# Ten elementwise operations of the Hypot stage on GpSimd in place of DVE

**Profile.** The page is one execution under the profiler, slowest core; times in us unless marked ns, Lnnn a source line. Parts: engine busy times, 40 slices in busy tenths (PEclk is TensorE's granted clock), DMA queues, the critical chain, the costliest instruction groups (busy, mean ns, idle before and its releaser), DMA issues.

```text
span 179.2 us, 1982 instructions; the slowest of 8 cores (176.3 to 179.2 us)
## 1 busy us (share of the span) xinstructions
PE 144.9 (81%) x626; PEld 100.1 (56%) x626; DVE 143.7 (80%) x309; ACT 111.6 (62%) x211; POOL 9.7 (5%) x18
## 2 busy tenths in 40 slices
PE   0069999999999996998459889978697999819880
PEld 0045555555565553564246679857485688716680
DVE  0288899999999999999997994598398357997672
ACT  2300799498967979986934845374266479970560
POOL 0000000000000000000003000000000026630000
PEclk9999999999999999999957999999999699996998
DMA  5899970000000000000000000000000000000004
GB/s 126 203 308 362 311 165 0 0 5 0 0 0 2 0 0 0 0 4 0 2 0 0 0 0 4 0 0 0 0 5 2 0 0 0 0 0 0 4 0 118
DMA packets 4062, 7.25 MB, mean 40 GB/s; under 512 B 850, under 2 KB 2516, under 8 KB 4052
## 3 DMA queue, kind: packets, MB, share of 16 engines
q1 hardware_dynamic: 3748, 6.80, 13.4%
q10 hardware_dynamic: 304, 0.33, 0.6%
HBM read 6.60 MB, written 0.53 MB: 40 GB/s over the span
## 4 chain that ended last, share of the span: by engine, by line
PE 50%; DVE 27%; ACT 9%; issue 6%; DMA 5%; SPq 0%; DVEq 0%
PE psum L1335 20%; PE psum L1350 11%; DVE arena L406 7%; DMA img<-x 5%; DVE arena L403 3%; ACT arena L1169 3%; PE psum L1615 2%; PE psum L1639 2%; ACT arena L1166 2%; PE psum L1405 2%; PE psum L1493 2%; DVE red L549 2%; DVE token L714 2%; ACT arena L1181 1%; PE psum L1569 1%
## 5 line engine op out<-in xcount | busy, mean ns | idle before, releaser
L403 DVE TENSOR_TENSOR arena<-arena 128x768 f32<-128x768 f32 (+2 forms) x38 | 27.6, 744 | 0.9 <-ACT arena L1000 0.6
L1335 PE MATMUL psum<-img,cst 128*128 128x512 f32 (+1 forms) x32 | 13.1, 535 | 10.4 <-DMA img<-x 10.4
L1350 PE MATMUL psum<-arena,nident 128*128 128x512 f32 (+1 forms) x48 | 18.4, 498 | 1.2 <-DVE arena L406 1.2
L406 DVE SCALAR_TENSOR_TENSOR arena<-arena 128x768 f32<-128x768 int16 (+8 forms) x25 | 19.0, 788 | 0.3 <-ACT arena L1013 0.3
L1405 PE MATMUL psum<-cst 128*128 128x256 f32 x52 | 13.9, 421 | 4.3 <-DVE arena L406 4.3
L1615 PE MATMUL psum<-arena,w1q 128*128 128x257 f32 x64 | 15.7, 410 | 0.4 <-DVE arena L755 0.4
L1335 PEld LDWEIGHTS psum<-img,cst 128*128 128x128 f32 x32 | 6.4, 206 | 15.2 <-issue 14.7
L1615 PEld LDWEIGHTS psum<-arena,w1q 128*128 128x128 f32 x64 | 13.2, 208 | 2.8 <-issue 0.6
L406 DVE SCALAR_TENSOR_TENSOR arena<-img 128x768 f32<-128x768 f32 x8 | 7.6, 955 | 8.8 <-DMA img<-x 8.3
L1405 PEld LDWEIGHTS psum<-cst 128*128 128x128 f32 x52 | 10.6, 210 | 6.7 <-DVE arena L406 4.7
L406 DVE SCALAR_TENSOR_TENSOR arena<-psum,cw,arena 128x256 f32<-128x256 f32 x20 | 9.2, 480 | 5.9 <-ACT arena L1166 3.4
(11 more groups left out here) (221 smaller groups left out, 332.9 us busy)
## 6 DMA issues: line engine op xcount, KB each, us to landing
stage<-w SPq DMA_DIRECT2D x2, 1024.0 KB, 16.4
img<-x SPq DMA_DIRECT2D x4, 387.0 KB, 8.0
img<-x SPq DMA_DIRECT2D x1, 774.0 KB, 11.1
win<-w_in SPq DMA_DIRECT2D x1, 768.0 KB, 17.9
cst<-const SPq DMA_DIRECT2D x1, 715.5 KB, 12.9
wout<-w_out SPq DMA_DIRECT2D x1, 256.0 KB, 10.4
out<-out SPq DMA_DIRECT2D x2, 128.0 KB
out<-out ACTq DMA_DIRECT2D x2, 128.0 KB
```

Of the source, the lines that this page charges most:

```text
L403: return v.tensor_tensor(o, a, b, op)
L406: return v.scalar_tensor_tensor(out=o, in0=a, scalar=s, in1=b, op0=op0, op1=op1)
L1335: ins = mm(dst, weight[:, :], src[:, a:b, :], start=start, stop=stop)
L1350: ins = mm(dst, weight[:, :], src[:, first - a:last - a, :], start=start, stop=stop, skip_group_check=more)
```

**Old kernel.**

| what | value |
|---|---|
| time, median of 3 runs (range) | 181.0 us (180.59 to 181.72) |
| the profiled execution: time / span | 180.95 us / 179.2 us |
| TensorE busy | 144.9 us (81%) |
| DVE busy | 143.7 us (80%), 309 instructions |
| ScalarE busy | 111.6 us (62%) |
| GpSimd busy | 9.7 us (5%), 18 instructions |
| chain that ended last, by engine | TensorE 50%, DVE 27%, ScalarE 9% |

**Reference program.**

```python
Ix, Iy = depthwise Sobel filters of x            # x: (16, 3, 256, 256) fp32
h = jnp.sum(jnp.hypot(Ix, Iy), axis=1)           # 16 x 256 tokens of 256
h = concatenate([cls_tok, h], axis=1)            # 257 tokens
h = h + attention(layernorm(h))                  # 27 queries: tokens of greatest norm
h = h + quantized_ffn(layernorm(h))
```

**Patch.** The scaled maximum of the first four pieces (maximum times reciprocal) and both channel sums of rows 0, 1 and 2 are issued by GpSimd, ahead of its other work. DVE keeps the scaled maximum of the last piece and the sums of row 3. The semaphores are split, so that each is raised by one engine. The other operations keep their order.

```diff
-            def scaled_maximum(i):
+            def last_scaled_maximum(i):
                 wait_older(fractions, i)
                 dve.wait_ge(recips, i + 1)
-                tt(of_pair(scaled, i), of_row(mx, i), of_pair(recip, i), ALU.mult).then_inc(scaleds, 1)
+                tt(of_pair(scaled, i), of_row(mx, i), of_pair(recip, i), ALU.mult).then_inc(scaled_last, 1)
...
             def fraction(i):
                 dve.wait_ge(quotients, i + 1)
-                dve.wait_ge(scaleds, i + 1)
+                if i < 4:
+                    dve.wait_ge(scaleds, i + 1)
+                else:
+                    dve.wait_ge(scaled_last, 1)
                 stt(of_pair(rest, i), of_pair(scaled, i), -2.0, of_pair(rest, i), ALU.add, ALU.mult).then_inc(fractions, 1)
...
             integer(0)
-            scaled_maximum(0)
             high_product(0)
...
             minimum(1)
-            scaled_maximum(1)
             integer(1)
...
             rest_of_both(1)
-            scaled_maximum(2)
             rest_divided(1)
...
             rest_divided(2)
-            scaled_maximum(3)
             fraction(2)
...
-            scaled_maximum(4)
+            last_scaled_maximum(4)
...
             root_twice(2)
-            first_two(0)
             cross_product(4)
-            all_three(0)
             magnitude(1)
-            first_two(1)
             root_last(2)
-            all_three(1)
             root_step(3)
             root_twice(3)
             magnitude(2)
             root_step(4)
-            first_two(2)
             root_twice(4)
             root_last(3)
-            all_three(2)
             root_last(4)
...
         @block.gpsimd
         def _(pool):
+            def scaled_maximum(i):
+                if OLDER[i] is not None:
+                    pool.wait_ge(fractions, OLDER[i] + 1)
+                pool.wait_ge(recips, i + 1)
+                nc.gpsimd.tensor_tensor(of_pair(scaled, i), of_row(mx, i), of_pair(recip, i), ALU.mult).then_inc(scaleds, 1)
+
+            for i in range(4):
+                scaled_maximum(i)
+            for r in range(3):
+                pool.wait_ge(magnitudes_out, r + 1)
+                nc.gpsimd.tensor_tensor(h5[:, r], seed[:, r, 0], seed[:, r, 1], ALU.add).then_inc(first_sums, 1)
+                pool.wait_ge(first_sums, r + 1)
+                nc.gpsimd.tensor_tensor(h5[:, r], h5[:, r], seed[:, r, 2], ALU.add).then_inc(h_ready, 1)
             pool.wait_ge(sd_ready, 1)
```

More of the change, by code:

```diff
@@ L271, in tower_kernel @@
         hi_pieces = sem("hi_pieces"); lo_pieces = sem("lo_pieces"); hi_products = sem("hi_products"); lo_products = sem("lo_products")
-        scaleds = sem("scaleds"); quot = sem("quot"); quot_16_ready = sem("quot_16_ready")
+        scaleds = sem("scaleds"); scaled_last = sem("scaled_last"); quot = sem("quot"); quot_16_ready = sem("quot_16_ready")
         first_rests = sem("first_rests"); rests = sem("rests"); quotients = sem("quotients"); fractions = sem("fractions")
@@ L278, in tower_kernel @@
         last_psum = sem("last_psum"); last_parts = sem("last_parts"); root_psum = sem("root_psum")
-        magnitudes_out = sem("magnitudes_out"); first_sums = sem("first_sums"); h_ready = sem("h_ready")
+        magnitudes_out = sem("magnitudes_out"); first_sums = sem("first_sums"); last_sum = sem("last_sum"); h_ready = sem("h_ready")
         wabs = sem("wabs"); wsum = sem("wsum"); wscale_ready = sem("wscale_ready")
@@ L536, in first_two @@
             def first_two(r):
-                dve.wait_ge(magnitudes_out, r + 1)
-                tt(h5[:, r], seed[:, r, 0], seed[:, r, 1], ALU.add).then_inc(first_sums, 1)
+                dve.wait_ge(magnitudes_out, 4)
+                tt(h5[:, r], seed[:, r, 0], seed[:, r, 1], ALU.add).then_inc(last_sum, 1)
             def all_three(r):
-                dve.wait_ge(magnitudes_out, r + 1 if r < 3 else len(PIECES))
-                dve.wait_ge(first_sums, r + 1)
+                dve.wait_ge(magnitudes_out, len(PIECES))
+                dve.wait_ge(last_sum, 1)
                 tt(h5[:, r], h5[:, r], seed[:, r, 2], ALU.add).then_inc(h_ready, 1)
```

**Outcome.** Slower: a run takes 1.3% more time than it did.

With the ten operations on GpSimd the kernel takes 183.37 us (median of 4 runs, 182.99 to 183.63) beside 180.8 us before (180.31 to 181.72): 1.34% slower by the ratio of the means, 1.0134, with a 95% interval of 1.0088 to 1.018 (the medians differ by 2.6 us). It is outside the predicted range, and slower where a little faster was predicted.

What follows compares the result with a forecast made beforehand. From 24 to 88 us TensorE and DVE were taken as both nearly full, DVE savings counting only where TensorE waits. 181.0 - 0.1 - 0.34 gave about 180.5 us, with 8 in 10 between 179.3 and 181.6 us.

Steps and rivals of the forecast that it cites:

- What DVE's relief is worth: 24 to 88 us: 5.25 us taken off DVE counts only where TensorE waits for it, leaving 0.1 and 0.34 us.
- cross product of piece 1: DVE operation needing the TensorE group that ends at 52.82 us; the first three products' 2.6 us turn into a wait there.
- cross product of piece 2: DVE operation after the fourth product, starting at 61.98 us right behind a TensorE group ending at 61.87 us; about 0.1 us gained.
- the first sum of row 2: DVE sum at 83.38 us, ahead of the doubling for which TensorE waits 0.51 us; moving it gains 0.34 us.
- What GpSimd's work costs DVE: GpSimd was idle here and each product is needed several microseconds later; no cost to DVE in the sum.
- an extreme, 186.7 us: DVE stands still during all 10.9 us of GpSimd against 5.25 us returned; slower by over 1% had chance 0.1.
- GpSimd's price: The ten operations moved to GpSimd: 0.64 us for 256 elements, so an estimated 10.9 us for the same work.

**Why the prediction missed.**

The prediction said 180.5 us, within 1% of before; it was 183.37 us.

**What DVE's relief is worth: right in the whole, with luck in the parts.** The prediction said that of 5.25 us saved on DVE only 0.44 us reach the end, because TensorE is as full as DVE, and the saved time turns into waits for it. With the ten operations left out on both engines the Hypot stage took 63.00 us instead of 63.49 us, 0.49 us less, and DVE waited 1.31 us for TensorE at the very cross product of piece 1 that the prediction had named. But 0.3 us of the gain were there by the cross product of piece 2, where the prediction had put about 0.1 us, and only some 0.2 us came behind it, where it had put 0.34 us for the first sum of row 2; that these two errors cancel is luck.

**What GpSimd's work costs DVE: wrong, and the step that failed.** The prediction set this to nothing in its sum: GpSimd "was idle here". It gave the possibility that the engines hinder each other only as an extreme, 186.7 us, with a chance of 0.1 for any time slower by over 1%. In the changed kernel DVE stood each time it had an operation with two SBUF inputs to start while GpSimd ran one that reads SBUF, and most of DVE's operations in this stretch are of this kind. The main cause of the loss is these holds: under the four products the runs of DVE took 4.32, 2.39, 4.31 and 2.90 us, and the same runs without GpSimd 2.82, 0.96, 2.69 and 1.94 us, so 1.50 + 1.43 + 1.62 + 0.96 = 5.5 us of standing. The four moved products had taken 3.2 us of DVE. That DVE was held and not merely fed late is shown by the kernel before with four unused products on GpSimd added: every DVE operation in its old place, and 188.54 us. That the reads are at fault is shown by memsets in the place of these products: 180.41 us beside 180.43 us.

**How that becomes 3.3 us.** Counted from the first integer quotient, the cross product of piece 2 came after 37.53 us with the ten operations left out, after 37.83 us before and after 40.55 us with the change. So 3.0 of the 5.5 us got through to it against the kernel that leaves the work out; most of the other 2.5 us filled waits for TensorE that DVE would have had (the three longest are 0.59, 1.31 and 0.18 us). Against before that is 2.7 us. With the products moved alone the stage was 2.75 us longer, with the sums moved alone 0.58 us, with both 3.30 us.

**The sums: the gain did not come.** The prediction gave 0.34 us for the first sum of row 2, which left DVE just ahead of a doubling that TensorE waits for. The doubling itself was then held by that sum on GpSimd, 0.72 instead of 0.42 us, and the fraction of the last piece by a sum of row 0, 0.89 instead of 0.41 us.

**GpSimd's price: too low.** The estimate was 10.9 us for ten operations. The four products took 8.6 us and the six sums 4.6 us, 13.1 us in all; one and the same product took 1.94 to 2.59 us, the longest where a DVE operation with two SBUF inputs had started 0.05 us ahead of it. Every product came in time, so the longer price cost nothing as a delay; but it lengthened the holds, which end when GpSimd's operation does.

**The sign could be read before.** The quantized stage of the kernel before already runs additions of GpSimd under DVE. In the timeline of that stretch, these are the rows of both engines around two of DVE's additions.

```profile
153.38 1.23 POOL L1321 TENSOR_TENSOR arena<-arena 128x256 f32<-128x256 f32 x2 [0.88 <-DVE arena L406]
...
154.48 0.43 DVE L403 TENSOR_TENSOR arena<-arena 128x256 f32<-128x256 f32 x1
...
155.50 1.41 POOL L1321 TENSOR_TENSOR arena<-arena 128x256 f32<-128x256 f32 x2 [0.90 <-DVE arena L406]
155.92 0.68 DVE L762 TENSOR_REDUCE arena<-arena 128x256 f32<-128x512 f32 x1
156.64 0.56 DVE L403 TENSOR_TENSOR arena<-arena 128x256 f32<-128x256 f32 x1
```

The addition at 156.64 us took 0.56 instead of some 0.42 us, and ended at 157.20: 0.29 us after GpSimd's end at 156.91 us. The reduction at 155.92 us, with one input, ran under GpSimd in its normal time (0.69 us where GpSimd was idle). Read as a third slower now and then, this looks harmless; read by its end, it says that the operation stood until GpSimd was through, and GpSimd's products in the Hypot stage are about three times as long as these additions.

**Why the time grew by 2.6 us and the stage by 3.3 us.** Behind the Hypot stage a core needs about 52.0 to 52.4 us up to the quantized stage and 37.5 to 38.3 us from there, or 1.5 to 1.9 us more in either where the granted clock was lower for a while. On the slowest core of the kernel before, the first 5 us of the quantized stage had a mean granted clock of 0.66, so in part 1.2 instead of 2.4 GHz, on another core of the same execution 1.00; these two needed 39.23 and 37.51 us to the end. In the profiled executions five of eight cores of the kernel before had one such loss, and with the change one of eight. The kernel without the ten operations had none, which would account for its time falling by more than its stage; with the products moved alone two cores of eight had one, and the slowest had it in both places. Whether the change brings this about, or chance, stays open; it was not isolated.

**What to carry to other kernels.**

GpSimd is no free second DVE: while it read SBUF, a DVE operation with two SBUF inputs waited for the end of GpSimd's operation, and one GpSimd product of 768 elements (1.94 to 2.59 us) cost DVE 1.4 to 1.6 us where the same product on DVE cost 0.87 us. So set against what DVE saves a hold of up to the length of each GpSimd operation that falls under such DVE work (5.5 us of standing under 8.6 us of products here), and look in the trace whether DVE's operations under it read PSUM or one tensor; those ran undisturbed here, as all did under a GpSimd memset. A hold is not listed as a wait: its mark is a DVE operation that is too long and ends one spacing after GpSimd's operation. And before any engine is relieved, find which engine it hands its work to: 5.25 us saved on DVE was worth 0.49 us in a stage where TensorE was as full.

**What the runs showed of the hardware that was not expected.**

The turn can also go the other way, for long. In the kernel before with the four products added unused on GpSimd, on three of the eight cores the third product took 9.11 us instead of 2.16 us. Rows of GpSimd and DVE on such a core:

```profile
48.58 9.11 POOL L1320 TENSOR_TENSOR out<-arena 128x768 f32<-128x768 f32 x1 [5.54 <-ACT arena L1015]
```

```profile
47.25 3.55 DVE L403 TENSOR_TENSOR arena<-arena 128x768 f32<-128x768 f32 x4
50.72 4.42 DVE L406 SCALAR_TENSOR_TENSOR arena<-arena 128x768 f32<-128x768 f32 x5
55.06 0.95 DVE L403 TENSOR_TENSOR arena<-arena 128x768 f32<-128x768 f32 x1
55.93 0.95 DVE L406 SCALAR_TENSOR_TENSOR arena<-arena,psum 128x768 f32<-128x768 int16 x1
56.80 1.44 DVE L403 TENSOR_TENSOR arena<-arena 128x512 f32<-128x512 f32 x1
```

After its start eight DVE operations with two SBUF inputs (two of the first row, five of the second, one of the third) began back to back, undisturbed; the first that reads PSUM started at 55.93 us, GpSimd ended 1.76 us later, and the next DVE operation with two SBUF inputs was held (1.44 instead of 0.68 us). The Trainium skill ("SBUF — State Buffer", section "🔬 SBUF: two separate sides") says that the one which starts first has the shared ports for its whole instruction and the other blocks fully. The traces agree (the last row, held until GpSimd's end), and show that a run of DVE operations can keep GpSimd out across their borders. On the other five cores GpSimd got in between two DVE operations of the same run. On this core and on the slowest one alike GpSimd's row starts 1.33 us after that of DVE's run; what decides is not seen in the traces and stays open.
